# Tanh layer of a graph network: order of the split, transpose and gate product inside a software-pipelined step

## The chip, the core and the metric

One core of a Trainium2 chip runs the whole program. The metric is device time in microseconds (us); smaller is better. TensorE (PE, with its weight loads as PEld), VectorE (DVE), ScalarE (ACT), GpSimd (POOL) and SyncE (SP, which only issues transfers here) each run their own instruction stream and meet at semaphores.

## The reference

A network of four graph layers over 12,500 nodes with 32 features and 400,000 edges sorted by destination. Each layer is `x = x + layer(relu(layernorm(x)))`. The change is in layer 1, the tanh layer, of which this is the core (per edge `e`, with source and destination node rows, a unit vector `y1`, and weights `w` made by a small two-layer network from the edge's numbers):

```python
xs = concat([x[edge_src, :8], x[edge_dst, :8]])            # 16 scalars per edge
xv = concat([x[edge_src, 8:], x[edge_dst, 8:]])            # 16 vectors of 3 per edge
s_out = PW_S * (einsum('eu,euw->ew', xs, wa_s) + INV_SQRT3 * einsum('eui,ei,euw->ew', xv, y1, wb_s))
g_out = PW_S * (einsum('eu,euw->ew', xs, wa_g) + INV_SQRT3 * einsum('eui,ei,euw->ew', xv, y1, wb_g))
v_out = PW_V * (... three products of xs, xv, y1, y2 with wc, wd, we ...)
s_act = TANH_GAIN * tanh(s_out);  gates = TANH_GAIN * tanh(g_out)
edge_ftr = concat([s_act, gates[:, :, None] * v_out]) * norm[:, None]
return segment_sum(edge_ftr, edge_dst)
```

The "dots" of the title are the products of the 16 vectors of an edge with its unit vector; their sums over three components are 16 further numbers per edge.

## The kernel before, in words

The tanh layer is `window_pass_1`. Edges go in 625 groups of 640 (128 partitions by T = 5 tiles). Every engine runs the same loop, `pipeline`, of steps: in step S, `at(k)` gives group S − k, so a group passes through seven steps and an engine works on up to seven groups in one step. The order of the work on each engine is the order in which `step` writes it out by hand. A loop body holds four steps.

What happens to a group, by stage:

- `at(0)`: SP loads the source indices (`idx`), the window's rows and the edge numbers; GpSimd gathers 640 source rows from memory with five indirect transfers (`gather_rows`, line 1401), which wait for `idx`.
- `at(1)`: VectorE makes a one-hot matrix (`wg.one_hot`, line 1691) and TensorE picks the destination rows with it (`wg.product`, line 1698); ScalarE copies destination and source rows into `x32` and `v16`; TensorE and ScalarE make the hidden numbers `he` (lines 2090 and 2001). SP loads `unit`, `weight` and `negrel` after a wait for `msg_ready` of four groups earlier, which line 1898 sets in the same step. GpSimd multiplies the vectors by `unit` into `dots` (line 1825), after its gathers, after the three loads, and after tile 3 of the product below.
- `at(2)`: VectorE sums `dots` into `x32` (line 1925). The 32 numbers of an edge are then split into three bf16 parts: ScalarE casts the high part (line 1970), VectorE subtracts (line 1935, `rest`), ScalarE casts the middle part (line 1988), VectorE subtracts again (line 1943, `low_ready`). TensorE transposes the parts into `p_xt` (line 2111; `p_xt` is a view of the bank `p_he`, and rows show that name), and ScalarE copies the result to `xt` (line 2013).
- `at(3)`: for each of five tiles TensorE spreads `xt` over partitions (`expand`, line 2024), VectorE multiplies by `he` (`tile_products`, line 1867), TensorE contracts with the second weights (`contract`, line 2052). Each `expand` waits for the product two tiles before.
- `at(4)`: ScalarE copies the sums (line 1959), TensorE adds quarters (line 2075), ScalarE applies tanh (line 1975), VectorE makes the gates (line 1875), TensorE makes the vector weights (line 2034), ScalarE builds a second one-hot matrix (`w.one_hot`, line 1189).
- `at(5)`: VectorE forms `gated` (line 1884) and the message (lines 1887, 1893 three times, 1898); TensorE sums it over edges (lines 1202, 1205); VectorE folds that (lines 1906, 1907).
- `at(6)`: TensorE adds four quarters (line 1210); VectorE adds the result to the node sums (`add_window`, line 1217). The address is taken from a table: `value_load` at line 1213 loads a register of VectorE's instruction stream before.

In step S, TensorE writes the transpose of group S − 2 last; the next step begins on TensorE with `expand` of that group.

Of the kernel before, what the change touches and what calls it, by code (L numbers as in the profile page):

```python
# [1702 lines left out]
def window_pass_1(nc, a):  # L1703
# [9 lines left out]
    with ExitStack() as ctx:  # L1713
# [15 lines left out]
        unit = [sb(f"unit{s}", [P, T, 3]) for s in range(UNROLL)]  # L1729
        weight = [sb(f"weight{s}", [P, T]) for s in range(UNROLL)]  # L1730
# [13 lines left out]
        gated = sb("gated", [P, T, 8])  # L1744
# [11 lines left out]
        pick_b = sb("pick_b", [P, 4, P], BF16)  # L1756
        idx_in = [sem(f"idx_in{s}") for s in range(UNROLL)]
# [14 lines left out]
        def _(sp):  # L1772
# [26 lines left out]
        def _(pool):  # L1799
# [9 lines left out]
            def step(at):  # L1809
# [7 lines left out]
                if g := at(1):  # L1817

                    s, s2 = g.slot(UNROLL), g.slot(2)
                    arrived(pool, loaded_b, g, LOADS_B)  # L1820
# [4 lines left out]
                    nc.gpsimd.tensor_mul(dots[s2][:], v16[s][:], spread(unit[s][:], [P, T, MUL1, 3], 2)).then_inc(dots_ready, 1)  # L1825
# [4 lines left out]
        def _(dve):  # L1830
# [39 lines left out]
            def gates(g):  # L1870

                s2 = g.slot(2)
                done(dve, bent_ready, g)
# [4 lines left out]
            def gated_weights(g):  # L1878
# [4 lines left out]
                free(dve, msg_ready, g, 1)  # L1883
                vec.tensor_mul(gated[:], along[s2][:], gate[s2][:, :, 8:16]).then_inc(gated_ready, 1)
# [10 lines left out]
            def along_products(g):  # L1895
                s, to = g.slot(UNROLL), mix[g.slot(2)]
                done(dve, gated_ready, g)
                vec.tensor_mul(to[:, :, :, 17:SLOT].rearrange("p t w (k u) -> p t w k u", u=9)[:, :, :, :, 8], spread(gated[:], [P, T, 8, 3], 3),
# [11 lines left out]
            def step(at):  # L1910
                if g := at(5):
                    gated_weights(g)
                if g := at(1):
                    arrived(dve, loaded_a, g, LOADS_A)
                    wg.one_hot(dve, g)
                if g := at(3):
                    tile_products(g, 0)
                if g := at(5):
                    vector_products(g, 0, 1)
                if g := at(6):  # L1920
                    w.add_window(dve, g)
# [9 lines left out]
                if g := at(2):  # L1931
                    s2 = g.slot(2)
                    done(dve, high_ready, g)
                    free(dve, low_ready, g, 2)
                    vec.tensor_sub(rest[s2][:], x32[s2][:], xs[s2][:, :, 0, :]).then_inc(rest_ready, 1)
                if g := at(3):
                    tile_products(g, 2)
                if g := at(4):
                    gates(g)
                if g := at(2):  # L1940
                    s2 = g.slot(2)
                    done(dve, mid_ready, g)
                    vec.tensor_sub(xs[s2][:, :, 2, :], rest[s2][:], xs[s2][:, :, 1, :]).then_inc(low_ready, 1)
# [10 lines left out]
        def _(act):  # L1954
# [6 lines left out]
            def step(at):  # L1961
                if g := at(4):
                    activate(g, 4, T)
                    arrived(act, loaded_b, g, LOADS_B)
                    w.one_hot(act, g, negrel[g.slot(UNROLL)])
                if g := at(2):
# [3 lines left out]
                    nc.scalar.copy(xs[s2][:, :, 0, :], x32[s2][:]).then_inc(high_ready, 1)  # L1970
                if g := at(4):
# [13 lines left out]
                if g := at(2):  # L1985
                    s2 = g.slot(2)
                    done(act, rest_ready, g)
                    nc.scalar.copy(xs[s2][:, :, 1, :], rest[s2][:]).then_inc(mid_ready, 1)
                if g := at(1):
# [7 lines left out]
                    done(act, he_mm, g)  # L1997
# [303 lines left out]
```

## Time and profile before

| | |
|---|---|
| median of three runs | 14,783.98 us (14,781.77 to 14,784.81) |
| profiled execution | 14,780.48 us, of it the span 14,778.3 us |
| busy over the whole span | PE 11,784.9, PEld 8,905.6, DVE 12,013.9, ACT 7,538.8, POOL 10,735.3 us |
| TensorE's mean granted clock | 0.883 of full speed |

The profile records every instruction of one execution. A busy time is the union of an engine's instructions; a recorded instruction can begin some tens of nanoseconds before the one ahead of it on its engine ends, so spacing of starts says what an instruction costs its engine. Idle time is put down to whatever released the engine. Names ending in q are an engine's instruction stream, which sets registers, waits and issues transfers.

### The profile page before, as it was taken

The numbers are of one execution on the slowest core, as the hardware profiler recorded it, in microseconds if no ns is written. First come the engines' busy times: TensorE is split into PE (matmuls) and PEld (weight loads), VectorE is DVE, ScalarE is ACT, GpSimd is POOL, SyncE is SP. The second block draws the span as 40 slices with busy tenths as digits, with TensorE's granted clock in tenths as the row PEclk, the third lists the DMA queues.
The fourth block names the chain that finished last, engine by engine and source line by source line (L and its number), as shares of the span: only waits on it lengthen the run. The fifth ranks groups of instructions, "written<-read, shape, count | busy, mean of one in ns | idle before, by whom it ended". The sixth has DMA issues, their size and how long they took to land. (4 is left out here: it accounts for less than half of the span.)

```text
span 14778.3 us, 442290 instructions
## 1 busy us (share of the span) xinstructions
PE 11784.9 (80%) x118719; PEld 8905.6 (60%) x119342; DVE 12013.9 (81%) x30815; ACT 7538.8 (51%) x23572; POOL 10735.3 (73%) x10550
## 2 busy tenths in 40 slices
PE   1555555555557888888888888887899999999999
PEld 1444444444445666666666666675677777777777
DVE  5777777777767999999999999986577777777776
ACT  0555555555544555555555555546644444444443
POOL 4777777777757777777777777747777777777775
PEclk8666666666668999999999999988899999999999
DMA  3555555555542222222222222217611111111111
GB/s 95 84 87 87 87 87 87 87 87 87 87 64 44 35 36 35 35 35 35 36 35 35 35 36 35 35 23 252 199 25 25 25 25 25 25 25 25 25 25 24
DMA packets 2705893, 840.25 MB, mean 57 GB/s; under 512 B 2232498, under 2 KB 2650073, under 8 KB 2704124
## 3 DMA queue, kind: packets, MB, share of 16 engines
q1 hardware_dynamic: 2212179, 616.76, 20.9%
q0 software_dynamic: 312320, 178.52, 9.6%
q10 hardware_dynamic: 181250, 43.25, 1.3%
q8 instruction: 66, 1.08, 0.0%
q14 instruction: 78, 0.64, 0.0%
HBM read 610.22 MB, written 226.58 MB: 57 GB/s over the span
## 5 line engine op out<-in xcount | busy, mean ns | idle before, releaser
L1401 POOL DMA_INDIRECT w_rows<-table,w_idx x9375 | 9630.9, 1027 | 2976.6 <-issue 2799.7
L1384 PE MATMUL w_p_deg<-w_hot_lo,w_hot_row 128*128 128x196 bf16 x6250 | 1802.0, 336 | 1562.5 <-DVE w_hot_lo L1329 1490.8
L1637 PE MATMUL w_p_w<-w_w,w_ht 128*128 128x256 f32 x12500 | 3033.3, 390 | 0.0
L1637 PEld LDWEIGHTS w_p_w<-w_w,w_ht 128*128 128x128 f32 x12500 | 2272.8, 190 | 404.3 <-issue 0.2
L1867 DVE TENSOR_TENSOR w_prod<-w_p_xe,w_he 128x512 f32<-128x512 f32 x3125 | 2128.9, 681 | 52.0 <-PE w_p_xe L2024 44.3
L1619 ACT ACTIVATE w_ht<-w_p_h 128x512 f32<-128x512 f32 x1875 | 851.1, 526 | 2270.6 <-PE w_p_h L1651 2270.6
L1358 ACT CAST w_counts<-w_p_count 128x784 uint8<-128x784 f32 x1875 | 1248.5, 706 | 1444.9 <-PE w_p_count L1385 1430.1
L1384 PEld LDWEIGHTS w_p_deg<-w_hot_lo,w_hot_row 128*128 128x128 bf16 x6250 | 833.7, 133 | 1690.8 <-issue 1598.8
L1385 PE MATMUL w_p_count<-w_hot_lo,w_hot_row 128*128 128x196 bf16 x6250 | 1814.5, 337 | 0.0
L2024 PE MATMUL w_p_xe<-w_xt,w_pick_b 128*128 128x128 bf16 x12500 | 1251.1, 223 | 565.5 <-ACT w_xt L2013 565.5
L1189 ACT ACTIVATE w_dist<-row_iota,w_negrel 128x32 f32<-128x32 f32 x6250 | 1459.2, 318 | 0.0
L2024 PEld LDWEIGHTS w_p_xe<-w_xt,w_pick_b 128*128 128x128 bf16 x12500 | 712.1, 98 | 1161.6 <-ACT w_xt L2013 486.8
L1959 ACT COPY w_sgt<-w_p_sgt 128x512 f32<-128x512 f32 x1250 | 532.7, 426 | 1680.8 <-PE w_p_sgt L2052 1666.5
L1329 DVE TENSOR_TENSOR w_hot_lo<-w_p_iota,w_pair 128x1960 bf16<-128x1960 f32 x625 | 1366.5, 2186 | 0.0
L2052 PE MATMUL w_p_sgt<-w_prod,w_wc 128*32 128x128 f32 x25000 | 1327.1, 284 | 1.5 <-DVE w_prod L1867 0.9
L1573 DVE TENSOR_TENSOR w_mix<-w_p_w,w_x 128x256 f32<-128x256 f32 x1875 | 706.6, 377 | 433.8 <-PE w_p_w L1637 343.4
L1893 DVE TENSOR_TENSOR w_mix<-w_mix,w_v 128x320 f32<-128x320 f32 x1875 | 1056.2, 590 | 0.1
L1578 DVE TENSOR_TENSOR w_mix<-w_p_w,w_sv 128x192 f32<-128x192 f32 x3125 | 983.5, 348 | 0.0
L1324 DVE TENSOR_TENSOR w_hot_row<-w_p_iota,w_pair 128x1280 bf16<-128x1280 f32 x625 | 924.2, 1479 | 0.0
L1147 ACT ACTIVATE w_dist<-row_iota,w_negrel 128x32 f32<-128x32 f32 x3125 | 730.5, 309 | 302.2 <-issue 275.0
L2075 PE MATMUL w_p_wv<-w_stack,w_sgt 128*128 128x64 f32 x6250 | 830.5, 280 | 46.6 <-ACT w_sgt L1959 0.4
L1385 PEld LDWEIGHTS w_p_count<-w_hot_lo,w_hot_row 128*128 128x128 bf16 x6250 | 837.9, 134 | 46.7
(225 smaller groups left out, 20574.3 us busy)
## 6 DMA issues: line engine op xcount, KB each, us to landing
counts<-w_counts SPq DMA_DIRECT2D x1250, 122.5 KB
d_small<-counts SPq DMA_DIRECT2D x388, 392.0 KB
w_rows<-table,w_idx POOLq DMA_INDIRECT x9375
w_rel_row<-rel_row SPq DMA_DIRECT2D x625, 120.0 KB
w_edge<-e SPq DMA_DIRECT2D x625, 80.0 KB
w_idx<-src SPq DMA_DIRECT2D x1875, 2.5 KB
w_negrel<-negrel SPq DMA_DIRECT2D x1875, 2.5 KB
w_nodes<-split SPq DMA_DIRECT2D x1875, 2.0 KB
```

What stands on the lines that cost most here:

```text
L1189: last = self.nc.scalar.activation(dist[:, t, :], self.a["row_iota"][:, 0:WIN], ACT.Abs, bias=negrel[:, t:t + 1])
L1329: vec.tensor_tensor(hot_lo[s2][:], spread(p_iota[:, P:], [P, PAIRS_G, SRC_LO], 1), spread(pair[s][:, :, 1], [P, PAIRS_G, SRC_LO], 2), ALU. ...
L1358: nc.scalar.copy(counts[s][:, 2 * b0:2 * b1, :].rearrange("q (b i) l -> q b (i l)", i=2), p_count[:, b0:b1, 0:2 * SRC_LO]).then_inc(count_ ...
L1384: nc.tensor.matmul(p_deg[:], hot_row[s2][:, b, :], hot_lo[s2][:, b, :], start=False, stop=False, skip_group_check=True)
L1385: last = nc.tensor.matmul(p_count[:, b // 2, b % 2 * SRC_LO:(b % 2 + 1) * SRC_LO], hot_row[s2][:, b, :], hot_lo[s2][:, b, :], start=True, ...
L1401: pool.indirect_dma_start(out=rows[:, t, :], out_offset=None, in_=table[0:N, :], in_offset=bass.IndirectOffsetOnAxis(ap=idx[:, t:t + 1], a ...
L1578: last = vec.tensor_mul(to[:, t, SCALAR:MIX].rearrange("p (k w u) -> p k w u", k=3, u=9)[:, :, :, 0:8], spread(pw[:, t - t0, 192:256].rear ...
L1637: last = nc.tensor.matmul(p_w[(g.base * len(BANKS) + bank) % WBANKS][:, (t - t0) * 256:(t - t0 + 1) * 256], ht[g.slot(UNROLL)][:, k, t * P ...
L1867: vec.tensor_mul(prod[b][:], p_xe[b][:].rearrange("p (i e) -> p i e", e=P), spread(he[g.slot(UNROLL)][:, t * P:(t + 1) * P], [P, 4, P], 1) ...
L1893: vec.tensor_mul(to[:, :, :, 17 + 9 * k:25 + 9 * k], to[:, :, :, 0:8], spread(v16[s][:, :, 0:8, k], [P, T, 8, 8], 2))
L2024: last = nc.tensor.matmul(p_xe[b][:, i * P:(i + 1) * P], pick_b[:, i, :], xt[g.slot(2)][:, t * P:(t + 1) * P], start=True, stop=True)
L2052: last = nc.tensor.matmul(p_sgt[QUAD * i:QUAD * (i + 1), t % 4 * P:(t % 4 + 1) * P], wc[:, i, :], prod[b][:, i, :], start=True, stop=True)
```

## The change

Nothing of the arithmetic changes. Five things move or are added in `window_pass_1`:

- SP loads the unit vectors twice: a new buffer `ahead` right behind `idx` in `at(0)`, for the dots alone, and `unit` as before. The dots wait for `ahead` and no longer for `unit`, `weight`, `negrel`; VectorE's `gates` gets the wait for these.
- VectorE: the sum of the dots comes second in the step, `add_window` third, the two subtractions and the one-hot matrix in the first half.
- ScalarE: the middle cast follows the high cast at once; the copy to `xt` comes in mid-step; the second one-hot matrix after it; the `he` activation last but one.
- TensorE: the transpose comes right behind `wg.product`; the `he` product after the vector weights.
- `gated` gets two buffers and is made in `at(4)`, between tiles 2 and 3, instead of at the head of `at(5)`.

```diff
+        ahead = [sb(f"ahead{s}", [P, T, 3]) for s in range(UNROLL)]
...
-        gated = sb("gated", [P, T, 8])
+        gated = [sb(f"gated{s}", [P, T, 8]) for s in range(2)]
...
                     sp.dma_start(idx[s][:], pick(a["src"], k)).then_inc(idx_in[s], 16)
+                    free(sp, dots_ready, g, UNROLL)
+                    sp.dma_start(ahead[s][:].rearrange("p t c -> p (t c)"), pick(a["unit"], k)).then_inc(ahead_in[s], 16)
...
-                    arrived(pool, loaded_b, g, LOADS_B)
+                    arrived(pool, ahead_in, g, 16)
...
-                    nc.gpsimd.tensor_mul(dots[s2][:], v16[s][:], spread(unit[s][:], [P, T, MUL1, 3], 2)).then_inc(dots_ready, 1)
+                    nc.gpsimd.tensor_mul(dots[s2][:], v16[s][:], spread(ahead[s][:], [P, T, MUL1, 3], 2)).then_inc(dots_ready, 1)
...
             def step(at):
                 if g := at(5):
                     gated_weights(g)
-                if g := at(1):
-                    arrived(dve, loaded_a, g, LOADS_A)
-                    wg.one_hot(dve, g)
-                if g := at(3):
-                    tile_products(g, 0)
-                if g := at(5):
-                    vector_products(g, 0, 1)
-                if g := at(6):
-                    w.add_window(dve, g)
                 if g := at(2):
                     done(dve, dots_ready, g)
                     free(dve, low_ready, g, 2)
                     vec.tensor_reduce(x32[g.slot(2)][:, :, 16:32], dots[g.slot(2)][:], AX.X, ALU.add).then_inc(q_ready, 1)
+                if g := at(6):
+                    w.add_window(dve, g)
+                if g := at(3):
+                    tile_products(g, 0)
+                if g := at(2):
+                    s2 = g.slot(2)
+                    done(dve, high_ready, g)
+                    free(dve, low_ready, g, 2)
+                    vec.tensor_sub(rest[s2][:], x32[s2][:], xs[s2][:, :, 0, :]).then_inc(rest_ready, 1)
+                if g := at(1):
+                    arrived(dve, loaded_a, g, LOADS_A)
+                    wg.one_hot(dve, g)
+                if g := at(5):
+                    vector_products(g, 0, 1)
+                if g := at(2):
+                    s2 = g.slot(2)
+                    done(dve, mid_ready, g)
+                    vec.tensor_sub(xs[s2][:, :, 2, :], rest[s2][:], xs[s2][:, :, 1, :]).then_inc(low_ready, 1)
                 if g := at(3):
                     tile_products(g, 1)
...
                     wg.product(pe, g)
-                    free(pe, he_ready, g, 1)
-                    free(pe, xt_ready, g, 2)
-                    for c0, c1 in ((0, 512), (512, GE)):
-                        last = nc.tensor.matmul(p_he[:, c0:c1], hidden.weights[:], hidden.emb[s][:, c0:c1], start=True, stop=True)
-                    last.then_inc(he_mm, 1)
+                if g := at(2):
+                    done(pe, low_ready, g)
+                    free(pe, xt_ready, g, 1)
+                    done(pe, he_ready, g)
+                    for e in range(T):
+                        last = nc.tensor.matmul(p_xt[:, e * P:(e + 1) * P], xs[g.slot(2)][:, e, :, :].rearrange("p s i -> p (s i)"),
+                                                ident_b[:], start=True, stop=True)
+                    last.then_inc(xt_mm, 1)
```

The program's own order of instructions shows what this does on two engines. First VectorE, from the head of a step in the loop, before (`w_mix` is the message, `w_hot_t` the one-hot matrix, `w_x` the numbers per edge, `acc_t` the node sums):

```order
L1884 TENSOR_TENSOR w_gated<-w_along,w_gate 128x40
L1887 TENSOR_TENSOR w_mix<-w_p_wv,w_gate 128x40x16
L1691 TENSOR_SCALAR w_hot_t<-w_rel_row,node_iota 96x640
L1865 REGISTER_ALU
L1867 TENSOR_TENSOR w_prod<-w_p_xe,w_he 128x512
L1893 TENSOR_TENSOR w_mix<-w_mix,w_v 128x40x8
L1213 ISA
L1213 TENSOR_LOAD base_sb
L1213 ISA x2
L1217 ISA
L1217 TENSOR_TENSOR acc_t<-acc_t,w_p_low 96x32
L764 REGISTER_ALU
```

The same place on VectorE in the changed kernel:

```order
L1897 TENSOR_TENSOR w_mix<-w_p_wv,w_gate 128x40x16
L764 REGISTER_ALU
L1926 TENSOR_REDUCE w_x<-w_dots 128x5x16
L1213 ISA
L1213 TENSOR_LOAD base_sb
L1213 ISA x2
L1217 ISA
L1217 TENSOR_TENSOR acc_t<-acc_t,w_p_low 96x32
L1869 REGISTER_ALU
L1871 TENSOR_TENSOR w_prod<-w_p_xe,w_he 128x512
L1935 TENSOR_TENSOR w_rest<-w_x,w_xs 128x160
L1691 TENSOR_SCALAR w_hot_t<-w_rel_row,node_iota 96x640
```

The sum of the dots, with its wait for GpSimd, has come ahead of the register load of line 1213 and of the step's first product; before, both stood ahead of it.

Next TensorE, from the product with the first one-hot matrix to the end of a step, before (`w_p_low` from `w_nodes` is `wg.product`, `w_p_he` from `w_emb` the `he` product, `w_p_he` from `w_ident_b` the transpose):

```order
L1698 MATMUL w_p_low<-w_nodes,w_hot_t 128x32 x5
L2090 MATMUL w_p_he<-w_emb,w_w 128x512
L2090 MATMUL w_p_he<-w_emb,w_w 128x128
L2052 MATMUL w_p_sgt<-w_prod,w_wc 32x128 x4
L2024 MATMUL w_p_xe<-w_xt,w_pick_b 128x128 x4
L2034 MATMUL w_p_wv<-w_wv,w_he 128x128 x5
L1202 MATMUL w_p_low<-w_mix,w_hot 32x288 x4
L1205 MATMUL w_p_low<-w_mix,w_hot 32x72 x4
L2052 MATMUL w_p_sgt<-w_prod,w_wc 32x128 x4
L2024 MATMUL w_p_xe<-w_xt,w_pick_b 128x128 x4
L2052 MATMUL w_p_sgt<-w_prod,w_wc 32x128 x4
L2111 MATMUL w_p_he<-w_ident_b,w_xs 96x128 x5
```

The same stretch of TensorE in the changed kernel:

```order
L1698 MATMUL w_p_low<-w_nodes,w_hot_t 128x32 x5
L2103 MATMUL w_p_he<-w_ident_b,w_xs 96x128 x5
L2064 MATMUL w_p_sgt<-w_prod,w_wc 32x128 x4
L2036 MATMUL w_p_xe<-w_xt,w_pick_b 128x128 x4
L2046 MATMUL w_p_wv<-w_wv,w_he 128x128 x5
L2116 MATMUL w_p_he<-w_emb,w_w 128x512
L2116 MATMUL w_p_he<-w_emb,w_w 128x128
L1202 MATMUL w_p_low<-w_mix,w_hot 32x288 x4
L1205 MATMUL w_p_low<-w_mix,w_hot 32x72 x4
L2064 MATMUL w_p_sgt<-w_prod,w_wc 32x128 x4
L2036 MATMUL w_p_xe<-w_xt,w_pick_b 128x128 x4
L2064 MATMUL w_p_sgt<-w_prod,w_wc 32x128 x4
```

The transpose has gone from the last place of the step to the second of this stretch, and the `he` product from there to behind the vector weights; the step now ends with a contraction.

## Rows read from the trace of the kernel before

**Rows 1.** 594 tanh steps: PE, PEld, DVE, ACT, POOL busy (instructions); clock, DMA share, GB/s.

```profile
4600.00:9700.00 5100.00, 4477.44 (x64712) 3239.64 (x65305) 4718.90 (x11280) 2986.94 (x11279) 3844.96 (x3562) 0.99 0.21 35
```

**Rows 2.** Waits in that stretch: us in total, times, longest.

```profile
PE w_p_xe L2024 <- ACT w_xt L2013: 537.3, 594, 1.0
...
POOL w_dots L1825 <- DMA w_negrel<-negrel: 294.3, 281, 2.5
POOL w_rows L1401 <- DMA w_idx<-src: 84.5, 103, 1.0
...
SPq L1792 <- DVE w_mix L1898: 1139.3, 593, 3.6
```

**Rows 3.** All engines in order of time at the turn of one step.

```profile
6012.20 0.69 ACT L2013 CAST w_xt<-w_p_he 96x640 bf16<-96x640 f32 x1
...
6012.95 0.40 PE L2024 MATMUL w_p_xe<-w_xt,w_pick_b 128*128 128x128 bf16 x4 [0.88 <-ACT w_xt L2013]
```

**Rows 4.** GpSimd in order of time: a gather, then one step's dots to the next.

```profile
6007.93 1.46 POOL L1401 DMA_INDIRECT w_rows<-table,w_idx  x1 [0.30 <-issue]
...
6011.81 0.64 POOL L1825 TENSOR_TENSOR w_dots<-w_v,w_unit 128x240 f32<-128x240 f32 x1 [1.18 <-DMA w_negrel<-negrel]
6013.04 0.97 POOL L1401 DMA_INDIRECT w_rows<-table,w_idx  x1 [0.59 <-issue]
...
6015.78 2.15 POOL L1401 DMA_INDIRECT w_rows<-table,w_idx  x1 [0.31 <-issue]
...
6019.48 0.95 POOL L1401 DMA_INDIRECT w_rows<-table,w_idx  x1 [0.30 <-issue]
6020.44 0.65 POOL L1825 TENSOR_TENSOR w_dots<-w_v,w_unit 128x240 f32<-128x240 f32 x1
```

**Rows 5.** The gathers of 594 steps: as a group, then minimum/median/maximum in ns.

```profile
L1401 POOL DMA_INDIRECT w_rows<-table,w_idx x2968 | 3462.5, 1167 | 955.5 <-issue 870.3 <-DMA w_idx<-src 84.5
...
L1401 POOL DMA_INDIRECT w_rows<-table,w_idx x2968: 940/969/2165, 4603.1 to 9699.6; - x198
```

**Rows 6.** VectorE in order of time over parts of two steps.

```profile
6006.27 0.17 DVE L1217 TENSOR_TENSOR acc_t<-acc_t,w_p_low 96x32 f32 x1
6006.36 0.39 DVE L1925 TENSOR_REDUCE w_x<-w_dots 128x80 f32<-128x240 f32 x1
6006.68 0.67 DVE L1867 TENSOR_TENSOR w_prod<-w_p_xe,w_he 128x512 f32<-128x512 f32 x1
6007.27 1.10 DVE L1893 TENSOR_TENSOR w_mix<-w_mix,w_v 128x320 f32<-128x320 f32 x2
6008.30 0.36 DVE L1898 TENSOR_TENSOR w_mix<-w_gated,w_unit 128x120 f32<-128x120 f32 x1
6008.50 0.31 DVE L1935 TENSOR_TENSOR w_rest<-w_x,w_xs 128x160 f32<-128x160 f32 x1
6008.73 0.67 DVE L1867 TENSOR_TENSOR w_prod<-w_p_xe,w_he 128x512 f32<-128x512 f32 x1
...
6009.48 0.31 DVE L1943 TENSOR_TENSOR w_xs<-w_rest,w_xs 128x160 bf16<-128x160 f32 x1
6009.72 0.68 DVE L1867 TENSOR_TENSOR w_prod<-w_p_xe,w_he 128x512 f32<-128x512 f32 x1
...
6013.17 0.37 DVE L1691 TENSOR_SCALAR w_hot_t<-w_rel_row,node_iota 96x640 bf16<-96x640 bf16 x1
6013.46 0.67 DVE L1867 TENSOR_TENSOR w_prod<-w_p_xe,w_he 128x512 f32<-128x512 f32 x1
```

**Rows 7.** One step's register load in VectorE's instruction stream, and the matmuls just before.

```profile
L1213 DVEq FUSED_REGOPS  x2: 46/118/190, 6004.9 to 6005.3; - x2
...
L1217 DVEq FUSED_REGOPS  x1: 46/46/46, 6005.7 to 6005.7; - x1
...
L2024 PE MATMUL w_p_xe<-w_xt,w_pick_b x4: 219/219/229, 6004.5 to 6004.6; 128*128 128x128 bf16 x4
```

**Rows 8.** The product `gated` in 594 steps: minimum/median/maximum in ns.

```profile
L1884 DVE TENSOR_TENSOR w_gated<-w_along,w_gate x594: 189/601/1084, 4602.2 to 9696.4; 128x40 f32<-128x40 f32 x198
```

More of the change, by code:

```diff
@@ L1756, in window_pass_1 @@
         pick_b = sb("pick_b", [P, 4, P], BF16)
+        ahead_in = [sem(f"ahead_in{s}") for s in range(UNROLL)]
         idx_in = [sem(f"idx_in{s}") for s in range(UNROLL)]
@@ L1882, in gated_weights @@
                 done(dve, gate_ready, g)
-                free(dve, msg_ready, g, 1)
-                vec.tensor_mul(gated[:], along[s2][:], gate[s2][:, :, 8:16]).then_inc(gated_ready, 1)
+                free(dve, msg_ready, g, 2)
+                vec.tensor_mul(gated[s2][:], along[s2][:], gate[s2][:, :, 8:16]).then_inc(gated_ready, 1)
+            def gated_weights(g):
+                s2 = g.slot(2)
+                done(dve, gated_ready, g)
                 done(dve, wv_ready, g)
@@ L1930, in step @@
                     along_products(g)
[L1931 to L1935, printed above, removed]
+                if g := at(4):
+                    gates(g)
                 if g := at(3):
@@ L1938, in step @@
                 if g := at(4):
[L1939 to L1943, printed above, removed]
+                    gated_part(g)
                 if g := at(3):
@@ L1970, in step @@
                     nc.scalar.copy(xs[s2][:, :, 0, :], x32[s2][:]).then_inc(high_ready, 1)
+                    done(act, rest_ready, g)
+                    nc.scalar.copy(xs[s2][:, :, 1, :], rest[s2][:]).then_inc(mid_ready, 1)
                 if g := at(4):
@@ L1985, in step @@
                 if g := at(2):
-                    s2 = g.slot(2)
-                    done(act, rest_ready, g)
-                    nc.scalar.copy(xs[s2][:, :, 1, :], rest[s2][:]).then_inc(mid_ready, 1)
+                    done(act, xt_mm, g)
+                    wait_count(act, xe_ready, g.times(T, -T))
+                    nc.scalar.copy(xt[g.slot(2)][0:SPLIT * 32, :], p_xt[:, 0:GE]).then_inc(xt_ready, 1)
+                if g := at(4):
+                    arrived(act, loaded_b, g, LOADS_B)
+                    w.one_hot(act, g, negrel[g.slot(UNROLL)])
                 if g := at(1):
@@ L2006, in step @@
                     nc.scalar.copy(mix[s2][:, :, :, 16], gate[s2][:, :, 0:8]).then_inc(gate_copied, 1)
+                if g := at(1):
+                    done(act, he_mm, g)
+                    wait_count(act, prod_ready, g.times(T, T - T * UNROLL))
+                    free(act, wv_ready, g, UNROLL)
+                    nc.scalar.activation(he[g.slot(UNROLL)][:], p_he[:, 0:GE], ACT.Relu, scale=0.2 ** 0.5 / 4.0).then_inc(he_ready, 1)
                 if g := at(3):
@@ L2096, in step @@
                     vector_weights(g)
+                if g := at(1):
+                    s = g.slot(UNROLL)
+                    free(pe, xt_ready, g, 1)
+                    free(pe, he_ready, g, 1)
+                    for c0, c1 in ((0, 512), (512, GE)):
+                        last = nc.tensor.matmul(p_he[:, c0:c1], hidden.weights[:], hidden.emb[s][:, c0:c1], start=True, stop=True)
+                    last.then_inc(he_mm, 1)
                 if g := at(5):
@@ L2105, in step @@
                     contract(g, 3)
-                if g := at(2):
-                    done(pe, low_ready, g)
-                    free(pe, xt_ready, g, 1)
-                    pe.wait_ge(he_ready, g.times(1, 2 if at(1) else 1))
-                    for e in range(T):
-                        last = nc.tensor.matmul(p_xt[:, e * P:(e + 1) * P], xs[g.slot(2)][:, e, :, :].rearrange("p s i -> p (s i)"),
-                                                ident_b[:], start=True, stop=True)
-                    last.then_inc(xt_mm, 1)
             pipeline(pe, step)
```

17 lines of the change are left out of this document (4 added, 13 removed).

## The prediction

> **What bounds the kernel now.** The slices of the page put the tanh layer, the third quarter of the span, where VectorE and TensorE are both near full; the change touches nothing else. The busy times of a window of 594 steps [rows 1] give 5100/594 = 8.586 us per step, of which VectorE is busy 4718.9/594 = 7.94, TensorE 7.54, GpSimd 6.47, ScalarE 5.03. No engine is full, so a chain sets the step. The list of waits in that window [rows 2] names it: once in every step TensorE waits for ScalarE's copy to `xt`, 537.3/594 = 0.905 us. The turn of a step shows how [rows 3]: the copy runs from 6012.20 to 6012.89, and the first `expand` starts at 6012.95 after 0.88 idle. The transpose stood last in the step and its copy first in the next, with nothing between for TensorE.
>
> The reader should then look at GpSimd, which is off this chain but not idle. A gather takes 1.167 us on average and there is 0.30 between two [rows 4, 5], so a step costs 5 x 1.167 + 4 x 0.30 + 0.65 for the dots + about 0.2 = 7.9 us, and the rest is waiting: 294.3/594 = 0.50 for the `negrel` load ahead of the dots and 84.5/594 = 0.14 for the indices [rows 2]. GpSimd has some 0.7 us of slack in a step of 8.59, and none in one of 7.9.
>
> **What the change removes.** The copy to `xt` moves some four microseconds ahead of its reader, so the whole 0.905 goes: 625 x 0.905 = 565 us if nothing else were late, a step of 7.68. VectorE's 7.94 busy is next. It falls a little: `gated` takes 0.60 in the median and 0.19 at least [rows 8], since the dots of GpSimd run beside it (0.64 at 6011.81 [rows 4]), and between tiles 2 and 3 they don't. So the two engines alone would allow about 7.9, VectorE's busy time with a few waits left over.
>
> **What it adds.** 625 loads `ahead`. SP's stream waits 1139.3/593 = 1.9 us per step for line 1898 [rows 2], and one issue there takes about half a microsecond, so the load is covered; it stands behind `idx` and delays nothing that the gathers wait for. Bare, it would cost 0.5 x 625 = 310. The second buffer of `gated` and the moved waits for `weight` cost nothing (loaded three steps earlier). ScalarE's moved casts and one-hot matrix lie in an engine with 3.5 us free per step. The transpose now stands ahead of the contraction of tile 1, which with everything after it on TensorE waits if the split is late; the split begins with the sum of the dots.
>
> **What is late next: the dots.** Before, the sum stood seventh on VectorE, with its result first needed at the end of the step. Now it is second, and `add_window`, the first product and the whole split stand behind its wait, in the same engine's order. A loop closes over two steps, and I add it from rows:
>
> - from the end of line 1898, 6008.30 + 0.36 = 6008.66 [rows 6], over three loads, the `idx` load of the next step and its landing, to the first gather at 6013.04 [rows 4]: 4.38;
> - five gathers and four gaps: 5.83 + 1.22 = 7.05 [rows 5];
> - the dots, which start at once (6020.43 to 6020.44): 0.65 [rows 4], and 0.06 to whoever waits, as in [rows 3];
> - from the sum to the end of line 1898, by the spacing of starts [rows 6]: sum 0.32, `add_window` 0.09, product 0.59, `rest` 0.23, one-hot 0.29, `w_mix` 0.52, last subtraction 0.24, product 0.59, two `w_mix` 1.03, line 1898 itself 0.36: together 4.26.
>
> That is 16.40 for two steps, **8.20 per step**. In the kernel before the same loop has slack: the sum of 6006.36 [rows 6] comes again two steps of 8.59 later, at 6023.5, and its dots end at 6021.09 [rows 4], 2.4 earlier.
>
> **The register load.** `add_window` needs an address that VectorE's stream loads, line 1213. One step's load begins at 6004.9 and its last register instruction ends at 6005.75, 0.86 later; and it begins just when the last of four matmuls at 6004.6 (0.22 long) has let the waiting product go [rows 7]. So the stream reads on only when a wait is released. Before, the load ran under a product and `w_mix`. In the new order the wait for the dots is directly ahead of it. If the dots are late, the load starts at their end, and `add_window` starts 0.9 after the sum instead of 0.32: 0.58 more in the loop, 16.98, **8.49 per step**. If the dots are in time the stream passes the wait early, and the load hides under the last product and line 1897. So the bounds of this term are 0 and 0.58. I take 0.58, because GpSimd's 7.9 leaves the dots late in any step near 8.2.
>
> **Gathers against VectorE.** A gather takes 0.94 at least and 2.165 at most [rows 5]; the one at 6007.93 took 1.46, as VectorE went through line 1893 twice, 1898 and 1935 without a break from 6007.27 to 6008.81 [rows 4, 6]. The stalls are 5 x (1.167 - 0.94) = 1.13 per step now. The new order breaks that run elsewhere (`rest` goes out, the gates come in; a `w_mix` and a subtraction now adjoin), so stalls can become 0.6 or 1.7: 0.25 to 0.3 per step either way, since a step has half of the loop.
>
> The Trainium skill, page "SBUF — State Buffer", section on the two separate sides, says that a VectorE instruction with two SBUF inputs and one on GpSimd share a port pair as an exclusive lock, held for the whole instruction by whichever starts first, and that a locked-out GpSimd can't write its descriptors. By that rule a gather inside a run waits for the end of the run, and a faster VectorE takes a larger share of GpSimd's time; the trace agrees in the gather of 1.46 and in `gated`. A reckoning that leaves this out would give the gathers 0.94 each, a loop of 15.85 and 7.93 per step.
>
> **The sum.** 8.586 - 8.49 = 0.096; times 625 is 60 us. The profiled execution took 14,780.5 (span 14,778.3 and 2.2 around it), so 14,720; the median of the runs lies 3.5 above it, which I leave aside.
>
> **Rivals.**
>
> 1. *The load hides* (the dots are just in time in most steps, or every second): 8.20, 0.386 x 625 = 241 us less, **14,540**. For it: the loop's first part varies, and its wait for indices shows in 103 of 594 steps only [rows 2]. Against it: GpSimd's 7.9.
> 2. *GpSimd drops out* because its gathers fall between the runs: 7.9 per step, 430 us less, **14,350**. For it: many gathers take 0.94 to 0.97. Against it: there are five, and VectorE's two-input work gets denser.
> 3. *Slower: the gathers meet two runs per step.* In the step of [rows 4] the five gathers and gaps span 6013.04 to 6020.43, 7.39. With 7.39 for 7.05 and the load exposed the loop is 17.32, 8.66; with a stall of 1.7 it is 17.55, 8.78. Between them 8.70, 70 us more, **14,850**. It decides from a loop of 17.17, that is from 0.19 more stall than on average now, so it is near.
> 4. *No gain by the removal:* the stall is simply replaced, wait for wait, by that for the dots: 8.55 to 8.60, within 0.2%, **14,780**.
>
> **How the numbers follow.** A change of 0.2% (30 us, 0.05 per step) is about what a measurement of this kernel can tell. The forecast (8.35 to 8.54) gets 0.36, rival 1 with what lies between 0.20, rival 2 0.05, rival 4 0.18, rival 3 0.21. Faster is the forecast's, rival 1's and rival 2's: 0.59 with the forecast's upper edge taken off; same is rival 4 and that edge, 0.20; slower is rival 3, 0.21. The range leaves out rival 2 and the worse half of rival 3: from just below rival 1, 14,490, to 14,880. The forecast's own range is 14,630 to 14,750.
>
> **What the changed profile would show.** Right: TensorE's wait for the copy to `xt` gone; the dots start within 0.05 of the last gather; the largest wait on VectorE is that of the sum, line 1926, for line 1828 on GpSimd, and behind it 0.5 idle ahead of `add_window`; `gated` at 0.2; steps of 8.4 to 8.5 in VectorE's spacing. Rival 1: `add_window` 0.1 after the sum starts to end. Rival 2: gathers at 0.95 throughout and the dots waiting for tile 3. Rival 3: mean gather above 1.25 us. I'd be wrong altogether if the sum waits little and another place stalls: TensorE at the transpose for the last subtraction, or VectorE at line 1916 for the sum over edges.

## The result, and the profile after

The changed kernel takes 14,759.8 us (median of 19 runs, 14,741.7 to 14,781.9), the kernel before beside it 14,784.8 (19 runs): a ratio of 0.9983, 95% interval 0.9977 to 0.9990. That is 25 us less where 60 were forecast: the right direction, and less than half of the size. It lies inside the wide range (14,490 to 14,880) and 10 us above the upper edge of the forecast's own (14,630 to 14,750). The profiled execution is one of the quicker ones, 14,747.7 us with a span of 14,745.7, so its rows show a gain of some 30 us rather than 25.

The window of [rows 1] in the changed kernel (PE, PEld, DVE, ACT, POOL busy; then clock, DMA share, GB/s):

```profile
4600.00:9700.00 5100.00, 4648.44 (x65679) 3326.45 (x65677) 4577.33 (x11347) 3107.35 (x11347) 3769.66 (x3582) 0.98 0.20 37
```

It now holds 597 steps (the count of line 1217) instead of 594: 5100/597 = 8.54 us per step. VectorE's busy time per step fell from 7.94 to 7.67, and still a step takes as good as the same. TensorE's granted clock has gone from 0.99 to 0.98, a column that the prediction passed over.

From the list of waits in that window, answering to [rows 2] (us in total, times, longest):

```profile
POOL w_rows L1401 <- DMA w_idx<-src: 481.9, 325, 2.2
PEld w_p_sgt L2064 <- DVE w_prod L1871: 391.2, 1106, 0.7
DVE w_held L1916 <- PE w_p_low L1205: 310.3, 597, 2.8
PE w_p_sgt L2064 <- ACT w_sgt L1971: 179.6, 597, 0.3
...
DVE acc_t L1217 <- issue: 144.7, 278, 0.6
...
PE w_p_he L2103 <- DVE w_xs L1944: 110.6, 269, 0.5
...
PE w_p_sgt L2064 <- DVE w_prod L1871: 68.5, 189, 0.6
...
DVE w_x L1926 <- POOL w_dots L1829: 53.9, 157, 0.4
```

VectorE's longest wait, for the sum over edges, is not new. The same wait in the kernel before:

```profile
DVE w_held L1906 <- PE w_p_low L1205: 301.6, 529, 1.6
```

TensorE's wait for the copy to `xt`, 537 us, is gone, and so is GpSimd's for `negrel`. GpSimd now waits for its indices, 482 us against 84.5. Ahead of `add_window` VectorE stands still for 0.52 with "issue" as the releaser, that is, for its own instruction stream, but in 278 of 597 steps only. TensorE has new short waits, which its list before didn't have: for ScalarE's copy to `sgt` 180 us, for the last subtraction (ahead of the transpose) 111, for a product (ahead of its contraction) 69. That is 359 us in place of the 537.

Two successive steps in order of time (start, duration, idle time ahead in brackets; lines between are cut at the dots). The first four lines are the same place in a step as the one that the prediction put together from [rows 4, 6, 7]:

```profile
6004.68 0.65 POOL L1829 TENSOR_TENSOR w_dots<-w_v,w_ahead 128x240 f32<-128x240 f32 x1
...
6005.36 0.40 DVE L1926 TENSOR_REDUCE w_x<-w_dots 128x80 f32<-128x240 f32 x1 [0.37 <-POOL w_dots L1829]
...
6006.26 0.18 DVE L1217 TENSOR_TENSOR acc_t<-acc_t,w_p_low 96x32 f32 x1 [0.49 <-issue]
6006.43 0.69 DVE L1871 TENSOR_TENSOR w_prod<-w_p_xe,w_he 128x512 f32<-128x512 f32 x1
...
6007.18 0.42 PE L2064 MATMUL w_p_sgt<-w_prod,w_wc 128*32 128x128 f32 x8 [0.37 <-DVE w_prod L1871]
...
6008.64 0.75 PE L2103 MATMUL w_p_he<-w_ident_b,w_xs 128*96 128x128 bf16 x5 [0.44 <-DVE w_xs L1944]
...
6010.31 2.20 PE L2046 MATMUL w_p_wv<-w_wv,w_he 128*128 128x128 f32 x10
...
6012.65 0.65 POOL L1829 TENSOR_TENSOR w_dots<-w_v,w_ahead 128x240 f32<-128x240 f32 x1
...
6013.59 0.23 DVE L1916 COPY w_held<-w_p_low 128x72 f32<-128x72 f32 x1 [1.72 <-PE w_p_low L1205]
...
6014.55 0.98 POOL L1401 DMA_INDIRECT w_rows<-table,w_idx  x1 [1.24 <-DMA w_idx<-src]
...
6015.45 0.39 DVE L1926 TENSOR_REDUCE w_x<-w_dots 128x80 f32<-128x240 f32 x1
6015.76 0.18 DVE L1217 TENSOR_TENSOR acc_t<-acc_t,w_p_low 96x32 f32 x1
```

In the first step the dots are late: the sum waits for them, the stream reads on only then, and `add_window` starts 0.90 after the sum began. In the second the dots end at 6013.30, the sum starts at 6015.45, and `add_window` follows it after 0.31: the load is hidden. The kernel alternates between the two: each of the 278 late steps is followed by one in time.

Between them TensorE shows something else: after the two waits at 6007 and 6008.6 the vector weights of line 2046 take 2.20 us, where one step earlier they took 1.33. The windows over the two places (same columns as above) say why:

```profile
6000.00:6003.00 3.00, 3.00 (x49) 2.19 (x48) 2.65 (x7) 2.89 (x12) 2.39 (x3) 1.00 0.22 38
...
6009.00:6012.00 3.00, 3.00 (x24) 2.47 (x23) 2.87 (x8) 2.54 (x10) 2.39 (x3) 0.50 0.06 8
```

The granted clock is 0.50, 1.2 GHz, from about 6008.7 on; 24 matmuls instead of 49 stand in three microseconds, and VectorE then waits 1.72 for the sum over edges. By the trace's clock records such stretches come 39 times in the window after (164 us in all), and came 20 times before (68 us).

The groups that answer to [rows 5, 8] (count, then busy us and mean ns):

```profile
L1889 DVE TENSOR_TENSOR w_gated<-w_along,w_gate 128x40 f32<-128x40 f32 x598 | 110.7, 185 | 0.0
L1401 POOL DMA_INDIRECT w_rows<-table,w_idx x2985 | 3382.2, 1133 | 1311.7 <-issue 747.8 <-DMA w_idx<-src 481.9 <-ACT w_v L1996 57.3
```

`gated` fell to 0.185, and a gather from 1.167 to 1.133 in the mean.

**The loop, measured.** Each term is the mean over the steps of the window, worked out from the records, for steps whose dots came late (278) and in time (319). The last two columns are the same for steps well away from a half-clock stretch (none from 43 us ahead of them to 9 us behind them; 158 and 156 steps):

```
                             forecast    late   in time   late, away   in time, away
end of 1908 -> first gather    4.38      4.17     4.25       4.18          4.25
five gathers and gaps          7.05      7.03     6.76       6.99          6.74
last gather -> dots            0         0.02     0.04       0.02          0.02
dots                           0.65      0.65     0.65       0.65          0.65
dots -> sum                    0.06      0.05     1.13       0.05          0.92
sum -> end of 1908             4.84      5.05     4.35       5.03          4.37
two steps                     16.98     16.97    17.19      16.93         16.94
```

(Line 1908 is line 1898 of before.) Where the loop binds, the two steps are as forecast to within 0.05, in part by luck: two of its terms are off by 0.2 in opposite directions. Where the dots are in time, about a microsecond of slack stands in it. Away from the half-clock stretches both kinds take as good as the same, so the in-time steps are carried along by the late ones; over all steps they take longer, since 37 of the 40 places where two in-time steps adjoin lie at a half-clock stretch (from 4 us ahead of it to 16 us behind it).

### The profile page after: what moved, and what is told of

It is laid out like the page before. It is cut to its first block and busy times, and to the rows that moved or that the text cites. A ratio compares the mean times of both kernels' runs of the same rounds, so it can differ in the third digit from the quotient of the medians.

```text
span 14745.7 us, 444461 instructions
## 1 busy us (share of the span) xinstructions
PE 11922.6 (81%) x119342; PEld 8966.7 (61%) x119342; DVE 11922.5 (81%) x30815; ACT 7643.3 (52%) x23572; POOL 10525.5 (71%) x10550
## 3 DMA queue, kind: packets, MB, share of 16 engines
q8 instruction: 66, 1.08, 0.0%
## 5 line engine op out<-in xcount | busy, mean ns | idle before, releaser
L1401 POOL DMA_INDIRECT w_rows<-table,w_idx x9375 | 9515.1, 1015 | 3351.9 <-issue 2680.6
L2064 PEld LDWEIGHTS w_p_sgt<-w_prod,w_wc 128*32 128x32 f32 x25000 | 529.7, 109 | 589.8 <-DVE w_prod L1871 412.9
L2046 PE MATMUL w_p_wv<-w_wv,w_he 128*128 128x128 f32 x6250 | 868.4, 288 | 0.5 <-ACT w_bent L1987 0.5
```

Source lines behind the costliest of these rows:

```text
L1401: pool.indirect_dma_start(out=rows[:, t, :], out_offset=None, in_=table[0:N, :], in_offset=bass.IndirectOffsetOnAxis(ap=idx[:, t:t + 1], a ...
L2064: last = nc.tensor.matmul(p_sgt[QUAD * i:QUAD * (i + 1), t % 4 * P:(t % 4 + 1) * P], wc[:, i, :], prod[b][:, i, :], start=True, stop=True)
```

## Experiments

Times are medians, ratios against runs of the kernel before on the same chip. Two theories: **loop** (the step is the two-step loop above, with the register load in it), and **clock** (what is missing of the gain went into stretches at half clock). Rivals were that the load is hidden and does not matter, that the loop is not what binds, and that the short waits of TensorE cost nothing beyond themselves.

### The register load ahead of the sum

```diff
+                base = w.window_base(dve, g) if (g := at(6)) else None
                 if g := at(2):
                     done(dve, dots_ready, g)
...
                 if g := at(6):
-                    w.add_window(dve, g)
+                    w.add_window(dve, g, base)
```

> The changed kernel with one move: the register load of line 1213 is issued ahead of the wait for the dots; add_window itself stays behind the sum. Loop theory (the step is set by a loop over two steps through the end of line 1908, idx, five gathers, dots, sum and back, with the load exposed when the dots are late): the sum to add_window falls from 0.61 us on average to about 0.31, the loop from 17.1 to 16.5 us, the step from 8.54 to 8.2 to 8.35, the time to 14,580 to 14,660. Clock rival (TensorE's low-clock stretches, 39 after against 20 before in the window from 4600 to 9700 us, set the step and the load is nothing): 14,740 to 14,780. Index rival (the load only fills a wait for the indices): no change either, and the wait for the indices grows.

14,616.5 (ratio 0.988, 0.9865 to 0.990), 143 us below the changed kernel (149 by the two ratios), inside the expected range. The group of `add_window` and that of the gathers, in 5,000 us:

```profile
L1221 DVE TENSOR_TENSOR acc_t<-acc_t,w_p_low 96x32 f32 x601 | 104.5, 174 | 0.0
...
L1405 POOL DMA_INDIRECT w_rows<-table,w_idx x3007 | 3673.4, 1222 | 925.0 <-issue 845.3 <-ACT w_v L2016 60.6 <-ACT w_v L2001 14.6
```

No idle time stands ahead of `add_window` any more. The dots are now late in every step but one, and the loop reads 4.28 + 7.33 + 0.02 + 0.65 + 0.06 + 4.30 = 16.63, a step of 8.315, which is the measured spacing. The sum to the end of line 1908 gave 0.75 back, and the gathers took 0.30 of it, at 1.222 us each. No half-clock stretch is left in the window either, so the 143 us are not the loop's alone. Away from such stretches the changed kernel's step is 8.46, and 8.315 here: 0.145 per step, 91 us, are the shorter loop, and the other 52 go with the stretches (8.543 for all steps against 8.46).

### The three loads of line 1792 a step later

```diff
-                if g := at(1):
+                if g := at(2):
                     s, k = g.slot(UNROLL), g.times(1)
                     free(sp, msg_ready, g, UNROLL)
```

This takes SP's wait for line 1898 of before, with the three loads behind it, out of the way of the next `idx`: in the changed kernel alone, together with the early register load, and in the kernel before.

> The changed kernel with one move: SyncE issues unit, weight and negrel of a group one step later, so their wait for line 1908 is already met and the next idx load is no longer queued behind it. Loop theory: the first gather starts 0.16 to 0.3 us after the dots in all steps (0.98 on average now), the loop over two steps is cut, GpSimd's own cycle of 7.7 us and VectorE's work are left; step 7.9 to 8.2, 14,400 to 14,550. If the exposed register load alone were the cause: no change, 14,740 to 14,780. Clock rival: no change beyond 20 us.

> Both moves, the register load ahead of the sum and the three loads a step later. Loop theory: GpSimd's cycle of 7.7 to 7.9 us and VectorE's are left, step 7.8 to 8.0, 14,340 to 14,440, and fewer low-clock stretches than the 39 of the changed kernel in the same window. Clock rival: 14,740 or a low clock in as many stretches.

> The kernel before with the one move of the second experiment: unit, weight and negrel a step later on SyncE. Loop theory: in the kernel before, the sum of the dots has 2.3 us of slack, TensorE's wait for the copy to xt sets the step; the waits of GpSimd for these loads change, the time does not: 14,760 to 14,800. Rival (the order of the loads is worth its 340 us in any order of the step): 14,400 to 14,600.

Measured: 14,414.1 (0.9745, 0.973 to 0.976), 14,410.7 (0.974, 0.973 to 0.976) and 14,782.4 (1.0003, 0.9993 to 1.0012). All three as expected. One changed digit takes 346 us off the changed kernel, and off the kernel before nothing: there the loop has slack, as the prediction reckoned, here it binds. From the end of line 1908 to the first gather it is now 2.83 instead of 4.21. Here too the half-clock stretches of the tanh layer are gone, so some 50 of the 346 us are the clock's. In time order, GpSimd in the kernel with both edits:

```profile
6003.25 0.64 POOL L1833 TENSOR_TENSOR w_dots<-w_v,w_ahead 128x240 f32<-128x240 f32 x1
6004.05 0.97 POOL L1405 DMA_INDIRECT w_rows<-table,w_idx  x1 [0.16 <-issue]
6005.33 0.95 POOL L1405 DMA_INDIRECT w_rows<-table,w_idx  x1 [0.31 <-DVE w_x L1931]
6006.59 1.18 POOL L1405 DMA_INDIRECT w_rows<-table,w_idx  x1 [0.30 <-issue]
6008.07 1.57 POOL L1405 DMA_INDIRECT w_rows<-table,w_idx  x1 [0.30 <-issue]
6009.94 0.95 POOL L1405 DMA_INDIRECT w_rows<-table,w_idx  x1 [0.31 <-issue]
6010.91 0.65 POOL L1833 TENSOR_TENSOR w_dots<-w_v,w_ahead 128x240 f32<-128x240 f32 x1
```

GpSimd waits for nobody: 0.16 + 7.15 + 0.02 + 0.65 = 7.98 is the mean step (7.976). With the dots in time in every step the early register load is worth 3 us, which is inside the noise.

### The dots on `unit` again

```diff
-                    arrived(pool, ahead_in, g, 16)
+                    arrived(pool, loaded_b, g, LOADS_B)
```

and without the load `ahead`; all else as changed.

> The changed kernel with one part undone: no load ahead, the dots wait for unit, weight and negrel as before. Loop theory: a loop over one step appears, from the end of line 1908 over the three loads to the dots 3.15 us (as in the kernel before, 6008.66 to 6011.81), dots 0.65, 0.06, then sum to the end of line 1908 5.0 us with the load exposed: 8.9 us per step, 14,950 to 15,000, the sum late in every step. If the own load of the dots is worth nothing: 14,740 to 14,780.

14,926.7 (ratio 1.009, 1.007 to 1.011): slower than both kernels, and 23 us below the range given. The waits of the dots and of `add_window`:

```profile
POOL w_dots L1827 <- DVE w_prod L1869: 487.9, 501, 2.5
...
DVE acc_t L1217 <- issue: 279.8, 537, 0.6
```

The dots wait 0.9 behind the last gather. The list puts it down to a product that had long been done (1.9 us before the dots at 6008.61); what had not come is the three loads behind line 1906. The dots start 3.10 us after its end in the mean, as the loop of one step wants (3.15), and the own load alone takes the wait away. So the new order without its own load would have been a loss of 133 us against the kernel before on the same chip (14,793.6), and the load is worth some 160.

### Small matmuls in TensorE's waits

```diff
+            def filler(bank):
+                for i in range(4):
+                    nc.tensor.matmul(bank[:, 0:P], pick_b[:, i, :], pick_b[:, 0, :], start=True, stop=True)
...
+                    filler(p_sgt)
                 pe.wait_ge(prod_ready, g.times(T, t + 1))
...
+                    filler(p_he)
+                    done(pe, low_ready, g)
```

They compute nothing that is read. First with both in the changed kernel, then each alone, and one ahead of the wait for `xt` in the kernel before (there the wait for a product moves ahead of the matmuls as well).

> The changed kernel with eight extra small matmuls per step on TensorE, four ahead of its wait for the first product and four ahead of its wait for the last subtraction, into banks that the next matmuls overwrite; results are the same. Clock theory (part of the gain is given back by stretches of 3.4 us at half clock, 39 in the window from 4600 to 9700 us against 20 before, which cost about 50 us of the layer): with these waits filled the stretches fall to under 15 and the time falls in spite of the extra work, to 14,690 to 14,735. Rival (the stretches are harmless, the loop over the dots alone sets the time): 14,750 to 14,800, as the extra 0.46 us of TensorE's work adds or is hidden.

> The changed kernel with the four small matmuls ahead of the wait for the first product alone. In the records the clock fell behind both waits, that for the first product (0.37 to 0.59 idle) and that for the last subtraction (0.44), less than 3 us apart. If both are needed for a fall, filling one takes nearly all of the stretches away, as filling both did: fewer than 12 of 39, 14,705 to 14,730. If each brings its own falls, about half stay, 14,730 to 14,750.

> The changed kernel with the four small matmuls ahead of the wait for the last subtraction alone. If both waits are needed for a fall, fewer than 12 stretches and 14,705 to 14,730; if each brings its own, about half stay, 14,730 to 14,750; if the other wait alone does it, 39 stay and 14,755.

> The kernel before, with four small matmuls more on TensorE ahead of its wait for the copy to xt (into a bank that the next expand overwrites). If TensorE's waits bring the half-clock stretches here too, they fall from 20 to below 8 in the five milliseconds of the window and the time by the 0.04 us per step that lies between all steps and those without such a stretch: 14,755 to 14,775. If the clock cost the kernel before nothing, 14,780 to 14,795. The comparison of the two kernels with the clock held is then this run against the changed kernel with fillers (14,710.6): the loop theory wants 45 to 75 us between them.

```
                     time     ratio to before (95%)      stretches  step   away
before             14,784.8                                 20      8.590  8.545
changed            14,759.8   0.9983 (0.9977, 0.9990)       39      8.543  8.46
both fillers       14,710.6   0.9950 (0.9937, 0.9964)        2      8.484  8.476
contraction only   14,723.3   0.9958 (0.9944, 0.9971)        3      8.508  8.500
transpose only     14,732.7   0.9967 (0.9955, 0.9980)        1      8.502  8.501
before, filler     14,742.1   0.9972 (0.9962, 0.9983)        8      8.532  8.516
```

(Stretches at half clock, the mean step, and the mean step well away from a stretch are worked out from the records of the window.) Work that nobody needs makes the kernel 27 to 49 us faster. The window of [rows 1] with both fillers, and of the kernel before with its one:

```profile
4600.00:9700.00 5100.00, 4808.61 (x70927) 3513.88 (x70927) 4603.96 (x11421) 3132.07 (x11422) 3781.86 (x3608) 1.00 0.21 37
```

```profile
4600.00:9700.00 5100.00, 4659.89 (x68131) 3366.65 (x68135) 4774.55 (x11359) 3007.48 (x11362) 3895.07 (x3588) 1.00 0.21 36
```

The granted clock reads 1.00 in both. In the changed kernel either filler alone takes nearly all of the stretches away. With the contraction filled, the transpose's wait stays (0.46 in the mean) and 3 falls are left, so that wait alone brings hardly any. That a fall needs both waits is not shown: the filler ahead of the transpose also shortens the wait for the product (where it is over 0.2, from 0.36 to 0.27 in the mean), and in the changed kernel 20 of the 39 stretches begin behind both waits, the other 19 behind the product's alone. The fillers also cost something themselves: away from a stretch the step is 8.476 with both and 8.50 with one, where it is 8.46 without. So the single fillers gain less because those steps are longer, and not because more stretches are left; the intervals of the three overlap, and the one in the transpose ends 3 us above the range given.

The filler in the kernel before was a miss: 14,742 where 14,755 to 14,775 were expected, and 31 us between the two kernels with fillers where 45 to 75 were wanted. My bound for before came from leaving out the steps at a stretch (8.549 against 8.590 for all), and the filler gave 0.058 per step instead of 0.041, with 12 stretches fewer. The records say that this filler does something besides: it shortens the steps away from a stretch as well, from 8.545 to 8.516. Two thirds of that stand at the turn of the step, where the first `expand` begins 0.056 behind the copy to `xt` instead of 0.075; the rest is open. So the 31 us are no clean measure of the loop. The steps away from a stretch, without any filler, lie 8.545 - 8.46 = 0.085 apart, 53 us, which is what the loop theory wanted.

### The run of VectorE broken, and two products less

Both on top of the kernel with the early register load and the later loads. First the order:

```diff
-                    vector_products(g, 1, 3)
+                    vector_products(g, 1, 2)
+                if g := at(3):
+                    tile_products(g, 2)
+                if g := at(5):
+                    vector_products(g, 2, 3)
                     along_products(g)
                 if g := at(4):
                     gates(g)
                 if g := at(3):
-                    tile_products(g, 2)
+                    tile_products(g, 3)
                 if g := at(4):
                     gated_part(g)
-                if g := at(3):
-                    tile_products(g, 3)
```

> Both moves of the third experiment, and VectorE's run of instructions with two SBUF inputs broken up: the product of tile 2 stands between the two w_mix products, gated behind the product of tile 3. Port theory (GpSimd's own cycle of 7.98 us is the bound there, 1.19 us of it gathers that wait for the end of a run on VectorE): the mean gather falls from 1.186 us to 1.05 to 1.13, the step to 7.85 to 7.92, the time to 14,330 to 14,375. Rival (the gathers' length has nothing to do with the runs): 14,400 to 14,425 and the mean gather as it was; or a later message that TensorE waits for, 14,430 and more.

then that kernel without two of the three `w_mix` products (two components of the vector messages stay nought), its order otherwise as before this edit:

> Both moves of the third experiment, and two of the three w_mix products per step left out (two components of the message are then nought, all other work stays): VectorE's longest run loses 1.03 us. Port theory: the mean gather falls from 1.186 us to 0.98 to 1.08, GpSimd's cycle to 7.0 to 7.4, and the step goes to what TensorE and ScalarE allow, 7.5 to 7.85, 14,110 to 14,330. Rival (gathers take 1.19 us whatever VectorE does): the step stays at GpSimd's 7.98, 14,400 to 14,420.

14,378.7 (0.973, 0.971 to 0.974), the lowest time here of a kernel that computes everything, 4 us above its range, and its step of 7.95 is above the 7.92 expected; and 14,380.0 (0.973, 0.971 to 0.974), 50 us above its range. The first lies 32 us below the kernel that it was made from, but only 22 by the ratios, whose intervals overlap; by the traces the step is 0.025 shorter, 16 us. The gathers of the three kernels, the one with both edits first:

```profile
L1405 POOL DMA_INDIRECT w_rows<-table,w_idx x3049 | 3615.5, 1186 | 844.5 <-issue 735.4 <-ACT w_v L2001 54.4 <-DVE w_x L1931 50.0
```

```profile
L1405 POOL DMA_INDIRECT w_rows<-table,w_idx x3044 | 3382.8, 1111 | 900.1 <-issue 855.4 <-ACT w_v L2003 1.5
```

```profile
L1405 POOL DMA_INDIRECT w_rows<-table,w_idx x3045 | 3338.2, 1096 | 916.8 <-issue 867.3 <-ACT w_v L2002 8.2
```

Breaking the run shortens a gather by 0.075, which is 0.37 per step, as the port theory expected (1.05 to 1.13). Leaving two products out, 1.03 us of VectorE's busy time per step, shortens it by 0.090, hardly more, where that theory wanted 0.98 to 1.08: a miss that stays open. The step went no lower than 7.95 in either, and GpSimd no longer binds: it waits 0.28 and 0.33 per step ahead of the dots, where it waited 0.02. The kernel with two products less has TensorE as good as full, 4462.60 of 4700 us:

```profile
4600.00:9300.00 4700.00, 4462.60 (x64977) 3225.66 (x64974) 3853.50 (x10045) 3065.18 (x11220) 3617.51 (x3545) 1.00 0.24 39
```

and its waits show VectorE idle for TensorE, 1.4 us per step, and TensorE for ScalarE's copy to `sgt`, 0.30 per step:

```profile
DVE w_held L1922 <- PE w_p_low L1205: 872.5, 615, 3.2
...
PE w_p_sgt L2070 <- ACT w_sgt L1977: 184.2, 613, 0.6
```

4462.60/4700 of 7.95 is 7.55 of work, and 0.30 for that wait make 7.85 of the 7.95. So the next bound is, by these rows, TensorE with this wait; no run took it away.

## Why the prediction came out as it did

**Right: the removal.** The wait for `xt` went as a whole, and nothing came in its place at line 2036. What came elsewhere on TensorE are the short waits, 359 us for 537.

**Right: the loop over two steps.** Its binding half is 16.97 for 16.98, and 16.93 away from the half-clock stretches; that it comes so near is in part luck, with 4.38 forecast too long by 0.21 and 4.84 too short by as much. Taking a term out shortens the time (the register load: 143 us, of them 91 in the loop; the queue on SP: 346 us), and the same edit on SP in the kernel before does nothing.

**Half right: the register load.** It is exposed, at 0.6 more from sum to `add_window` (0.90 for 0.31), as forecast, but in 47% of the steps, not in all. I reasoned that GpSimd's 7.9 leaves the dots late in any step near 8.2; the trace has long and short steps in turn, with the dots late in one and early in the next. This did not change the sum: the loop closes over two steps, so dots that are late in every second step are enough to set both steps. Rival 1's condition, that the load hides in every second step, came true, and its 14,540 did not follow, for this reason.

**Small, and no sign was forecast: the gathers.** 1.133 for 1.167; neither 1.25 nor 0.95. The Trainium skill, page "SBUF — State Buffer", section "SBUF: two separate sides", has a port pair that a VectorE instruction with two SBUF inputs and a GpSimd instruction that reads SBUF lock against each other, each for its whole length. The runs agree in the main: breaking one run shortened the mean gather from 1.186 to 1.111, and `gated` without GpSimd's dots beside it takes 0.185. Longer gathers, as in rival 3, came in the kernel with the early load (1.222), but not here.

**Wrong: the sum.** "8.586 - 8.49 = 0.096" takes a loop added from rows at full clock away from a mean step that holds stretches at half clock, and so puts the cost of such stretches in the changed kernel at nothing. That cost is the term that failed. The changed kernel has 39 of them where there were 20. Away from them its step is 8.46, 0.03 less than the forecast's 8.49; over all steps it is 8.543. So the stretches keep 0.083 per step, 52 us, and the shorter loop gives 19 back: 60 - 52 + 19 = 27, against 25 measured. Like with like, away from stretches in both kernels, the change gains 0.085 per step, 53 us; over all steps 0.047, since the falls cost the kernel before 0.045 and the changed one 0.083. These steps are chosen from the records, not made by an edit; that the stretches cost time is shown by the fillers, which remove them and 27 to 49 us, in spite of what they cost. Their step of 8.484 agrees with 8.49 by luck, since with both of them the dots are late in 202 of 601 steps only.

The term was in the rows: [rows 1] show 0.99, not 1.00, for the kernel before. I said what would be late when the `xt` wait goes, and not what the new short waits do to TensorE's clock.

The measured change is 0.17%, so it lies within the 0.2% that had a chance of 0.20, near rival 4's time but not by its mechanism: the sum's wait for the dots is 54 us in the whole window, where the wait for `xt` had been 537.

**The signs named in advance.** The `xt` wait gone: yes. Dots within 0.05 of the last gather: yes, 0.03 in the mean. `gated` at 0.2: yes. The sum on the dots as VectorE's largest wait: no, 54 us in 157 steps, far behind the sum over edges with 310 (302 before); the idle time ahead of `add_window` is there in nearly every second step. Steps of 8.4 to 8.5: 8.54, and 8.46 away from the stretches. The sign of being wrong altogether, a sum that waits little and a stall elsewhere, is there in part: the transpose waits 111 us for the last subtraction, which is new. The edits show the loop in force all the same.

**Open.** Why the filler in the kernel before shortens the steps away from a stretch, beyond the earlier `expand`; why one filler in the changed kernel makes them longer than two do; why two products less shortened the gathers hardly more than the broken run; whether the wait for the product alone brings a fall; and what tells the steps that bring one from the others: in the kernel before all 594 steps have the wait for `xt`, and 20 of them a fall. Why the short waits of the changed kernel bring more falls than the one long wait before is thus not shown either.

## What to carry to other kernels

Before subtracting a step added from rows from a measured mean, look whether the mean holds stretches that the rows don't, the granted clock first: 0.99 over five milliseconds stood for 0.045 per step, 28 us, more than the whole gain that was measured. When an instruction is moved up an in-order engine, follow it around to its own input over as many steps as the loop takes; the dearest piece found here was not on any compute engine but in SP's queue, where the indices stood behind a wait for something else. A load of an address belongs ahead of the wait that it doesn't depend on, since the stream does not read past the wait.

## What the runs showed of the hardware

- **Short waits, half clock.** TensorE, busy for 91% of the window, fell to 0.50 (1.2 GHz), as in the window from 6009 to 6012, after two waits of 0.37 and 0.44; in the kernel before, by its records, each of the 20 falls came after the wait for `xt`, 0.88 to 0.97 long, and most such waits brought none. The Trainium skill, page "TensorE: Matmul & The Clock Gate", section "A second HAM failure mode: psum-queue depth-cycling", tells of a kernel whose short idle gaps between groups of matmuls made the clock swing between its two levels; the trace agrees, 39 stretches with the gaps and 1 to 3 with one or both of them filled. Filling a gap with idle matmuls paid here: 27 to 49 us.
- **A register load behind a wait.** From the sum to `add_window` it is 0.92 where the load was exposed and 0.34 where it was hidden; no engine's busy time shows the 0.58, and the profile lists it as idle with "issue" as the releaser.
- **A gather's length depends on VectorE's order of work.** The same gather took 1.222 us in the mean with the early load, 1.186 with both moves, and 1.111 when one run of VectorE's work was broken up with nothing left out.
